# Half of the PSUM copies behind the fp32 transposes, moved from ScalarE to VectorE

**Profiler page.** One profiled execution on the slowest core, in us unless ns is written; L12 is line 12 of the kernel. 1 busy time (PEld: TensorE's weight loads), 2 busy tenths in 40 slices (PEclk: granted clock), 3 DMA queues, 4 the chain that ended last, 5 costly groups with the idle time before them and its releaser, 6 DMA issues.

```text
span 3204.2 us, 32627 instructions; the slowest of 8 cores (3197.3 to 3204.2 us)
## 1 busy us (share of the span) xinstructions
PE 1917.3 (60%) x9877; PEld 1035.1 (32%) x10048; DVE 1706.9 (53%) x2885; ACT 1491.2 (47%) x1672; POOL 6.5 (0%) x11
## 2 busy tenths in 40 slices
PE   4766555677655566766555565564665645656545
PEld 2333333343333333433223232232332322323222
DVE  2155667655656766566554544544545444454453
ACT  2444444444444445444344444544445545455453
POOL 0000000000000000000000000000000000000000
PEclk9877778888777788878777787877877878878777
DMA  5521110111111101100501110111101111011110
GB/s 107 110 61 66 66 66 35 58 66 66 40 66 66 65 28 66 66 25 29 144 1 66 66 39 28 66 66 66 60 6 66 66 66 66 1 66 66 66 53 27
DMA packets 34571, 184.67 MB, mean 58 GB/s; under 512 B 2528, under 2 KB 2656, under 8 KB 26208
## 3 DMA queue, kind: packets, MB, share of 16 engines
q1 hardware_dynamic: 27120, 167.90, 13.9%
q0 software_dynamic: 7280, 14.68, 3.0%
HBM read 113.36 MB, written 83.89 MB: 62 GB/s over the span
## 4 chain that ended last, share of the span: by engine, by line
PE 49%; DVE 21%; ACT 11%; DVEq 6%; issue 5%; ACTq 4%; DMA 2%; POOL 0%; POOLq 0%; SPq 0%
PE psF L303 41%; DVEq L150 6%; PE psF L369 5%; ACTq L150 4%; DVE kk L403 4%; DVE u_tm L458 3%; ACT ufm L353 2%; DVE u_tm L622 2%; DVE kk L600 2%; DVE vv L604 2%; PE psB L345 2%; DMA WB<-A 2%; PE psF L257 2%; ACT kk L598 2%; ACT xy L379 1%
## 5 line engine op out<-in xcount | busy, mean ns | idle before, releaser
L345 PE MATMUL psB<-ibf,u_tm 128*128 128x128 bf16 x1536 | 140.9, 274 | 653.5 <-DVE statbuf L444 342.9
L303 PE MATMUL psF<-ufm,WA 128*128 128x512 bf16 x1988 | 469.2, 396 | 53.4 <-ACT ufm L353 39.1
L303 PE MATMUL psF<-ufm,Mb 128*128 128x512 bf16 x1987 | 469.6, 395 | 40.3 <-ACT ufm L353 36.4
L303 PE MATMUL psF<-u_tm,WB 128*128 128x512 bf16 x995 | 258.5, 423 | 313.2 <-DVE u_tm L622 310.7
L353 ACT ACTIVATE ufm<-psB 128x1024 bf16<-128x1024 bf16 x192 | 196.5, 1023 | 409.5 <-PE psB L345 397.9
L345 PEld LDWEIGHTS psB<-ibf,u_tm 128*128 128x128 bf16 x1536 | 133.3, 127 | 669.5 <-issue 665.8
L303 PEld LDWEIGHTS psF<-ufm,WA 128*128 128x128 bf16 x2048 | 204.6, 101 | 305.6 <-issue 92.1
L303 PEld LDWEIGHTS psF<-ufm,Mb 128*128 128x128 bf16 x2048 | 206.1, 101 | 296.1 <-issue 75.1
L303 PEld LDWEIGHTS psF<-u_tm,WB 128*128 128x128 bf16 x1024 | 108.3, 107 | 459.6 <-issue 365.0
L303 PE MATMUL psF<-ufm,WB 128*128 128x512 bf16 x1008 | 222.8, 379 | 0.8
L369 PE MATMUL psF<-i,Y 128*128 128x128 f32 x1024 | 165.5, 311 | 80.4 <-DVE Y L495 48.6
(11 more groups left out here) (89 smaller groups left out, 2446.4 us busy)
## 6 DMA issues: line engine op xcount, KB each, us to landing
xy<-x SPq DMA_DIRECT2D x16, 2048.0 KB, 8.7
y1sp<-Y SPq DMA_DIRECT2D x16, 2048.0 KB, 6.4
Y<-y1sp SPq DMA_DIRECT2D x16, 2048.0 KB, 10.2
out<-xy SPq DMA_DIRECT2D x16, 2048.0 KB, 9.5
u2sp<-ufm SPq DMA_DIRECT2D x16, 1024.0 KB, 4.2
ufm<-u2sp SPq DMA_DIRECT2D x16, 1024.0 KB, 5.8
WB<-A POOLq DMA_DIRECT2D x2, 2048.0 KB, 31.7
WA<-Wt POOLq DMA_DIRECT2D x1, 2048.0 KB, 31.6
```

What stands on the lines that cost most here:

```text
L303: ins = t.matmul(out=bank, lhsT=lhs[:, D * k + 128 * mb: D * k + 128 * mb + 128], rhs=rhs[:, 512 * k: 512 * k + 512], start=(k == 0), stop ...
L345: ins = t.transpose(out=bank[:, 512 * ci + 128 * s_: 512 * ci + 128 * s_ + 128], in_=src_tm[:, 1024 * s_ + 128 * c: 1024 * s_ + 128 * c + ...
```

**Starting point.**

| | before |
|---|---|
| median time | 3207.67 us |
| profiled execution: time, span | 3205.93 us, 3204.2 us |
| spans of the 8 cores | 3197.3 to 3204.2 us |
| busy: PE, PE weight loads | 1917.3 us (60%), 1035.1 us (32%) |
| busy: DVE | 1706.9 us (53%) |
| busy: ACT | 1491.2 us (47%) |
| mean granted TensorE clock, both dies | 0.80 to 0.80 of full speed |
| shares of the chain that ended last | PE 49%, DVE 21%, ACT 11%, DVEq 6%, issue 5%, ACTq 4% |

**Computes.**

```python
def ffn(x, W, A1, A2, b):            # "macaron" half step
    return tanh(((x @ W) @ A1) @ A2 + b)

def attn(x, Wq, Wk, Wv, Wo, ...):    # linear attention, per channel
    fmap = lambda t: elu(t) + 1.0
    Q = fmap(x @ Wq + bq); K = fmap(x @ Wk + bk); V = x @ Wv + bv
    KV = sum(K * V, axis=1); Ksum = sum(K, axis=1)      # over the sequence
    out = (Q * KV / (Q * Ksum + 1e-6)) @ Wo + bo
    return gelu(out)

x = x + 0.5 * ffn(layernorm(x), ...)      # x: (32, 2048, 1024) f32
x = x +       attn(layernorm(x), ...)
x = x + 0.5 * ffn(layernorm(x), ...)
```

**Modification.** In both helpers the copies of even number stay on ScalarE and those of odd number become a `tensor_copy` on VectorE, with a cost of 660 ns for the scheduler in place of 700. In `fm_to_tm` each copy also writes a name of its own (`dst_cn[b]`), beside the shared name that it wrote before; nothing reads the new names.

```diff
 # tm_to_fm_f32, for c in range(8)
-            tok_e = B.op("scalar",
-                         lambda s, c=c, bank=bank: s.activation(
-                             out=dst_fm[:, 512 * c: 512 * c + 512],
-                             in_=bank, func=AF.Copy),
-                         writes=[dst_names[c]], waits=[tokt], cost=700.0)
+            if c % 2 == 0:
+                tok_e = B.op("scalar",
+                             lambda s, c=c, bank=bank: s.activation(
+                                 out=dst_fm[:, 512 * c: 512 * c + 512],
+                                 in_=bank, func=AF.Copy),
+                             writes=[dst_names[c]], waits=[tokt], cost=700.0)
+            else:
+                tok_e = B.op("vector",
+                             lambda v, c=c, bank=bank: v.tensor_copy(
+                                 out=dst_fm[:, 512 * c: 512 * c + 512], in_=bank),
+                             writes=[dst_names[c]], waits=[tokt], cost=660.0)
 # fm_to_tm, for b in range(8)
+        dst_cn = [f"{dst_name}%{b}" for b in range(8)]
...
-                         writes=[dst_name], waits=[tokt], cost=700.0)
+            if b % 2 == 0:
+                tok_e = B.op("scalar",
...
+                             writes=[dst_name, dst_cn[b]], waits=[tokt], cost=700.0)
+            else:
+                tok_e = B.op("vector",
+                             lambda v, s_=s_, ch0=ch0, bank=bank: v.tensor_copy(
+                                 out=dst_tm[:, 1024 * s_ + 128 * ch0: 1024 * s_ + 128 * ch0 + 512],
+                                 in_=bank),
+                             writes=[dst_name, dst_cn[b]], waits=[tokt], cost=660.0)
             psf_free[bi] = tok_e
```

More of the change, by code:

```diff
@@ L377, in fm_to_tm @@
                         waits=[psf_free[bi]], cost=700.0)
[L378 to L381, removed]
-                         writes=[dst_name], waits=[tokt], cost=700.0)
+            if b % 2 == 0:
+                tok_e = B.op("scalar",
+                             lambda s, s_=s_, ch0=ch0, bank=bank: s.activation(
+                                 out=dst_tm[:, 1024 * s_ + 128 * ch0: 1024 * s_ + 128 * ch0 + 512],
+                                 in_=bank, func=AF.Copy),
+                             writes=[dst_name, dst_cn[b]], waits=[tokt], cost=700.0)
+            else:
+                tok_e = B.op("vector",
+                             lambda v, s_=s_, ch0=ch0, bank=bank: v.tensor_copy(
+                                 out=dst_tm[:, 1024 * s_ + 128 * ch0: 1024 * s_ + 128 * ch0 + 512],
+                                 in_=bank),
+                             writes=[dst_name, dst_cn[b]], waits=[tokt], cost=660.0)
             psf_free[bi] = tok_e
```

**Estimate beforehand.** VectorE's layernorm was taken to set the pace where the change acts. The terms 38 + 19 + 14 = 71 us, less about 15, gave 3264 us, range 3222 to 3315; slower 0.83, same 0.07, faster 0.10.

**After the run.** The edit cost 2.4% of the run time.

The changed kernel takes 3282.0 us (median) against 3208.5 us for the kernel before on the same chip: a ratio of 1.0239, 95% interval 1.0211 to 1.0267. It is slower, by 77 us (2.39% of 3208.5). In the profiled execution the cores' spans are 3273.3 to 3281.3 us, where before they were 3197.3 to 3204.2.

A forecast was written before the change was run, and what follows sets the result against it.

The forecast's parts named there:

- Layernorm on VectorE sets the pace; four Y copies are 2.4 us a tile, 38 us: First pass: four Y copies at 0.6 us fall into VectorE's full stretch, 2.4 us a tile, 38 us in 16.
- The VectorE copies delay the eight multiply-add operations of the second pass, 19 us; nothing becomes parallel, hand-overs cost 14 us: `fm_to_tm`: two VectorE copies before or between second-pass L604 operations, 19 us; still serial, 0.3 us a call, 14 us for 48.
- In the first pass these copies fit in part into VectorE's gap of 2.77 us; set at zero: First pass, `fm_to_tm`: copies queue behind VectorE's sums but fit partly into its 2.77 us gap before 707.28; set at zero.
- Some vanishes in drain gaps and in a higher clock; take off 15: Whole kernel: part of the 71 us vanishes in VectorE's drain gaps and a higher clock after idle time; about 15 off.
- 12 copies a tile pair: Both helpers: the change takes 12 copies a tile pair from ScalarE, 596 ns each, to VectorE, estimated at 600.
- The other side, 3190 us through a less loaded ScalarE: Each tile: VectorE copies in gaps, ScalarE's squares and TensorE's projections half a microsecond earlier; about 3190 us; faster 0.10.

**Why the prediction was right in direction and near in size.**

**The main cause.** The change puts 256 copies of 0.69 us, 175 us of work, on VectorE, most of them at places where VectorE or a short chain through it sets the pace, and takes them from ScalarE, which had time there. 77 us of this show in the time. In the first pass the stretch from the spill of Y to TensorE's start on the normalized tile grew from 36.15 us a tile to 40.15, and nothing else in the tile grew. The copies of Y moved alone cost 38.6 us (ratio 1.0126), those of the other helper moved alone 39.0 us (1.0122), and together 77. In the first pass the cost doesn't hang on the serial order: in a kernel in which the copies of a call don't wait for each other, the same stretch took 34.0 us with all copies on ScalarE and 38.3 with the same split. The whole of that kernel took 3121.0 us and with the split 3216.3; but of these 95 us, 33 lie in the second pass, where on the slowest core they show as a lower clock of TensorE.

**"Layernorm on VectorE sets the pace; four Y copies are 2.4 us a tile, 38 us": right.** The Y copies alone cost 38.6 us. They were sized at 0.60 us and are 0.685, and a part falls into small gaps. One of them also waits for the spill to land, 16.0 us over the span; with the spill cut in eight this wait fell to 0.7 us, and the time was 3289.5 us, no better. So the loss doesn't hang on this wait.

**"The VectorE copies delay the eight multiply-add operations of the second pass, 19 us; nothing becomes parallel, hand-overs cost 14 us": right in kind, both terms mis-sized.** Together the prediction had 33 us for the helper `fm_to_tm`, and alone it cost 39.0. The chain's pitch was put at 0.70 us (0.60 and a hand-over of 0.1) and is 0.805: a pair of copies takes 1.61 us, 0.595 + 0.69 for the work and 0.33 for two hand-overs. For the second pass this made 29 us, and TensorE's start on the output projection did come 1.7 us a tile later, 27 us in 16 tiles. That the sum came out so near is luck, for its parts were others: 1.1 us a tile were the slower chain, where 0.3 was forecast, 0.6 were the one VectorE copy left between the multiply-adds, where two were forecast, and the second call in the tile cost nothing (37.1 us to the normalized tile, before and after). The time of the pass grew by 1.08 us a tile only, 17 us, as the clock gave back 0.5 (below).

**"In the first pass these copies fit in part into VectorE's gap of 2.77 us; set at zero": this step failed.** The last copy of vv ended 6.81 us after the spill's issue instead of 5.50. The gap lay behind the chain and not beside it: VectorE's idle time was the wait for the last copy, and each copy added to the chain pushes that end out. With this helper alone changed, the last spill of the first pass came 20 us later, where the prediction had 5. The difference is about what the forecast fell short by.

**"Some vanishes in drain gaps and in a higher clock; take off 15": right in kind.** TensorE's mean granted clock over the whole span did not rise; it was 0.80 before and 0.792 to 0.796 after. But behind the longer wait of the second pass it did: the output projection ran at 0.88 in place of 0.85 and took 15.9 us in place of 16.4, which is 8 us in 16 tiles. The part of a first-pass tile outside VectorE's stretch fell from 56.1 us to 55.9, another 4. The two stretches that VectorE holds up grew by 16 x 4.0 + 16 x 1.7 = 91 us by the means, and less 12 that is 79, against 77 measured. So the prediction's 71 us was too small ahead of the deduction, and the deduction about right. With it, 3264 us was 18 short of 3282, inside the stated range.

**"12 copies a tile pair": a miscount.** It is 4 of Y, 4 of vv and 8 of xy, 16 in both passes. No term used the 12.

**The other side, 3190 us through a less loaded ScalarE, did not come.** In `fm_to_tm` an emptier ScalarE is worth nothing, since it wasn't what the copies waited for. Freed of drains and of the shared name, it alone keeps pace with TensorE's transposes (0.51 us a copy, 3.07 us for the 24 transposes of six copies), so a second engine has little left to speed up. The Trainium skill, in TensorEngine Tiling (Array Packing), section PSUM Bottleneck, advises to use both ScalarE and VectorE for emptying PSUM, once a faster TensorE makes these copies the bottleneck. Here TensorE waited for VectorE's layernorm (24.09 us in the tile looked at before the change), and the split cost 77 us: the advice doesn't carry over to a place where VectorE is the engine that others wait for.

**What the prediction overlooked** is where the larger lever lay: the shared name made each copy wait for the one before, also for one whose data was not ready. With all copies on ScalarE, removing it took the kernel from 3205.5 us to 3121.0, ratio 0.9742 (0.9725 to 0.9759), some 20 us of it by a higher clock of TensorE in the second pass. This is no part of the change's effect; the name is there before and after.

What stays open: why TensorE got the lower clock in the second pass on some cores and not on others of one execution, with the same program. It decides what the alternation in `fm_to_tm` costs in the free order: 53 us by the medians, 40 by the ratios, of which 20 lie in the first pass, in the stretch that VectorE paces. Why the second call of a second-pass tile cost nothing wasn't tried, nor how the first pass's loss divides between queueing behind VectorE's sums and hand-overs.

**What to carry to other kernels.**

Before work is moved to an engine with a lower busy share, look at the stretch in question: here VectorE had 53% of the span and ScalarE 47%, but in the layernorm stretch everyone waited for VectorE. An engine's idle time in front of an operation is no free room when the moved work is what that operation waits for. And when several engines are to share a group of copies, see first whether they depend on each other through a common name; if so, splitting adds hand-overs and no overlap, and freeing the order may bring more than a second engine would. Last, before a difference of some tens of us is put down to a copy, compare the cores of one execution and the granted clock in the same stretch.

**What the runs showed of the hardware that was not expected.**

- A copy of 128x512 f32 from PSUM takes 690 ns on VectorE and 595 on ScalarE. The Trainium skill, VectorE: DVE Perf Modes, section The TRN2 errata, gives 120 + 512 cycles at 0.96 GHz for it, 658 ns as an estimate; the measured 690 is 5% longer and decides.
- Copies on ScalarE follow each other every 0.51 us without a drain (six in 3.04 us) and every 0.67 with one (seven in 4.67), though one alone shows 0.60. The drain thus costs 0.16 us a copy, not the 0.07 that the single durations suggest.
- With the copies of `fm_to_tm` split and free of each other, the cores of one execution took 3135.7 to 3173.0 us. The 64 matmuls with `Mb` took 13.8 to 14.0 us on the short cores (but for the last tile), at a granted clock of 1.00, and 15.7 to 16.9 on the long ones, at 0.83 to 0.89.
